# First expert layer stored by slot, its weighted sum and norm made inside the linear attention, and the weight split moved beside the experts

## The edit

The first expert layer writes its result tiles in slot order, with a plain store from the SyncE queue, in place of GpSimd's scatter. Its combine stage is gone: inside the linear attention GpSimd gathers the two result rows of each token (four gathers per image), VectorE adds them with their weights and computes the norm's statistics of that image, and ScalarE computes its factors. The split of the second layer's weights moves from the linear attention to the first experts, wholly on GpSimd, one piece after every fourth slot tile. The GpSimd loops are unrolled and take their row numbers straight from the routing tables, so that VectorE's copies of them are gone in both expert layers. The second layer still scatters by token and has its combine stage.

```diff
+        self.by_slot = not self.split
+        if self.by_slot:
+            self.slots = k.sb(f"{tag}_slots", [P, self.TOP, TILES], U32)
+        rows = self.SLOT_TILES * P if self.by_slot else TOK * self.TOP
+        self.y_dram = nc.dram_tensor(f"{tag}_results", [rows, C], F32, kind="Internal").ap()
...
-    def high(self, act):
-        def body(at, first, last):
-            act.wait_ge(self.loaded[at.b], 16 * (at.round + 1))
-            self.nc.scalar.activation(self.piece(self.moe.w_high, at), self.raw[:, at.b, :],
-                                      ACT.Copy).then_inc(self.high_ready, 1)
-        return body
...
+    def load(self, sp, j):
+        if j >= 2:
+            sp.wait_ge(self.low_ready, j - 1)
+        sp.dma_start(self.raw[:, j % 2, :], self.piece(self.dram, j)).then_inc(self.loaded[j % 2], 16)
+    def divide(self, pool, j):
+        raw, high = self.raw[:, j % 2, :], self.piece(self.moe.w_high, j)
+        pool.wait_ge(self.loaded[j % 2], 16 * (j // 2 + 1))
+        self.nc.gpsimd.tensor_copy(high, raw).then_inc(self.high_ready, 1)
+        pool.wait_ge(self.high_ready, j + 1)
+        self.nc.gpsimd.tensor_tensor(self.piece(self.moe.w_low, j), raw, high, ALU.subtract).then_inc(self.low_ready, 1)
...
-            def add_output(at, first, last):
-                pool.wait_ge(heads_ready, at.n + 3)
-                t = T[:, bass.ds(2 * at.n, 2), :]
-                nc.gpsimd.tensor_tensor(t, t, heads[:, at.b], ALU.add).then_inc(tok_ready, 1)
-            pipeline(pool, [(0, add_output), (0, split.low(pool))], N, 2)
+            def gather(m, t):
+                if m >= 4 and t == 0:
+                    pool.wait_ge(ys_read, m - 3)
+                for c in range(moe.TOP):
+                    nc.gpsimd.indirect_dma_start(
+                        ys[:, m % 4, t, c, :], None, moe.y_dram,
+                        bass.IndirectOffsetOnAxis(ap=moe.slots[:, c, 2 * m + t:2 * m + t + 1],
+                                                  axis=0)).then_inc(ys_in[m % 4], 16)
+            def add_output(n):
+                pool.wait_ge(heads_ready, n + 3)
+                t = T[:, 2 * n:2 * n + 2, :]
+                nc.gpsimd.tensor_tensor(t, t, heads[:, n % 2], ALU.add).then_inc(tok_ready, 1)
+            for m in range(2):
+                for t in range(2):
+                    gather(m, t)
+            for m in range(N + 5):
+                if m + 2 < N:
+                    for t in range(2):
+                        gather(m + 2, t)
+                if m >= 5:
+                    add_output(m - 5)
...
-            norm_on_scalar(act)
+            nc.scalar.preload_act_table_set("natural_log_exp_and_others")
...
+            def norm_factors(at, first, last):
+                act.wait_ge(var_ready, at.n + 1)
+                nc.scalar.activation(log_var[:], mean_var[:, at.b4, :, 1], ACT.Ln, bias=top.eps5[:]).then_inc(log_ready, 1)
+                act.wait_ge(log_ready, at.n + 1)
+                nc.scalar.activation(rstd[:, at.b4, :], log_var[:], ACT.Exp, scale=-0.5).then_inc(rstd_ready, 1)
+                act.wait_ge(rstd_ready, at.n + 1)
+                for t in range(2):
+                    ins = nc.scalar.activation(shift[:, at.b4, t:t + 1], neg_mean[:, at.b4, t:t + 1], ACT.Copy,
+                                               scale=rstd[:, at.b4, t:t + 1])
+                ins.then_inc(ln_ready, 1)
             def normed(at, first, last):
+                act.wait_ge(ln_ready, at.n + 1)
                 act.wait_ge(xT_ps, at.n + 1)
                 for t in range(2):
-                    tile = 2 * at.n + t
                     ins = nc.scalar.activation(
-                        xn[:, at.b, t, :], T[:, bass.ds(tile, 1), :].rearrange("p t c -> p (t c)"), ACT.Identity,
-                        bias=shift[:, bass.ds(tile, 1)], scale=top.ln_rstd[:, bass.ds(tile, 1)])
+                        xn[:, at.b, t, :], T[:, bass.ds(2 * at.n + t, 1), :].rearrange("p t c -> p (t c)"), ACT.Identity,
+                        bias=shift[:, at.b4, t:t + 1], scale=rstd[:, at.b4, t:t + 1])
...
-            pipeline(act, [(-2, normed), (-1, transposed), (0, parts), (1, split.high(act))], N, 2)
+            pipeline(act, [(-1, transposed), (0, parts), (-3, norm_factors), (-2, normed)], N, 4)
...
-            norm_on_vector(dve)
-            nc.vector.scalar_tensor_tensor(shift[:], top.ln_mean[:], -1.0, top.ln_rstd[:], ALU.mult,
-                                           ALU.mult).then_inc(shift_ready, 1)
...
+            def moe_output(at, first, last):
+                of_tile = lambda t: T[:, bass.ds(2 * at.n + t, 1), :].rearrange("p t c -> p (t c)")
+                dve.wait_ge(ys_in[at.b4], 16 * 2 * moe.TOP * (at.round + 1))
+                for c in range(moe.TOP):
+                    for t in range(2):
+                        ins = nc.vector.scalar_tensor_tensor(
+                            of_tile(t), ys[:, at.b4, t, c, :], moe.weight[:, c, bass.ds(2 * at.n + t, 1)], of_tile(t),
+                            ALU.mult, ALU.add)
+                    ins.then_inc((first_added, ys_read)[c], 1)
+                    dve.wait_ge((first_added, ys_read)[c], at.n + 1)
+                for t in range(2):
+                    ins = nc.vector.bn_stats(stats[:, t, :], of_tile(t))
+                ins.then_inc(stats_ready, 1)
+                dve.wait_ge(stats_ready, at.n + 1)
+                for t in range(2):
+                    ins = nc.vector.bn_aggr(mean_var[:, at.b4, t, :], stats[:, t, :])
+                ins.then_inc(aggregated, 1)
+                dve.wait_ge(aggregated, at.n + 1)
+                nc.vector.tensor_scalar(neg_mean[:, at.b4, :], mean_var[:, at.b4, :, 0], -1.0, None,
+                                        ALU.mult).then_inc(var_ready, 1)
...
-                nc.vector.tensor_tensor(kv[:, at.b, 0:C], SUM(at.b)[:, 0:C], own[:, 0:C], ALU.mult)
-                nc.vector.tensor_scalar(kv[:, at.b, C:], own[:, C:], SUM(at.b)[:, C:], None,
-                                        ALU.mult).then_inc(sum_ready, 1)
+                nc.vector.tensor_tensor(kv[:, at.b, :], SUM(at.b), own[:], ALU.mult).then_inc(sum_ready, 1)
...
-            pipeline(dve, [(2, normalise), (0, features), (1, sums), (3, statistics)], N, 2)
+            pipeline(dve, [(2, normalise), (0, features), (1, sums), (-3, moe_output), (3, statistics)], N, 4)
...
+            if moe.by_slot:
+                nc.vector.tensor_copy(moe.slots[:], slot[:])
...
-                wait_apart(pool, xg_ps, at.n + 1, passed)
-                wait_apart(pool, from_ready, at.n + 1, passed)
+            def gather(n):
+                pool.wait_ge(xg_ps, n + 1)
                 nc.gpsimd.indirect_dma_start(
-                    xg[:, at.b4, :], None, moe.xn_dram,
-                    bass.IndirectOffsetOnAxis(ap=from_row[:, at.b4, :], axis=0)).then_inc(gathered[at.b4], 16)
-            def scatter(at, first, last):
-                wait_apart(pool, to_ready, at.n + 1, passed)
-                wait_apart(pool, y_ready, at.n + 3, passed)
+                    xg[:, n % 4, :], None, moe.xn_dram,
+                    bass.IndirectOffsetOnAxis(ap=moe.gather[:, n:n + 1], axis=0)).then_inc(gathered[n % 4], 16)
+            def scatter(n):
+                pool.wait_ge(y_ready, n + 3)
                 nc.gpsimd.indirect_dma_start(
-                    moe.y_dram, bass.IndirectOffsetOnAxis(ap=to_row[:, at.b4, :], axis=0),
-                    y[:, at.b4, :], None, bounds_check=TOK * moe.TOP - 1,
-                    oob_is_err=False).then_inc(scattered[at.b4], 16)
-            pipeline(pool, [(-3, gather), (2, scatter)], SLOT_TILES)
+                    moe.y_dram, bass.IndirectOffsetOnAxis(ap=moe.scatter[:, n:n + 1], axis=0),
+                    y[:, n % 4, :], None, bounds_check=TOK * moe.TOP - 1,
+                    oob_is_err=False).then_inc(scattered[n % 4], 16)
+            for step in range(-3, SLOT_TILES + 2):
+                if step + 3 < SLOT_TILES:
+                    gather(step + 3)
+                if step >= 2 and not moe.by_slot:
+                    scatter(step - 2)
+                if split and step >= 2 and step % 4 == 2 and step // 4 < split.pieces:
+                    split.divide(pool, step // 4)
             for b in range(4):
                 pool.wait_ge(scattered[b], 16 * ((SLOT_TILES - b + 3) // 4))
+        if moe.by_slot:
+            @block.sync
+            def _(sp):
+                for n in range(SLOT_TILES):
+                    if split and n % 4 == 0 and n // 4 < split.pieces:
+                        split.load(sp, n // 4)
+                    sp.wait_ge(y_ready, n + 3)
+                    sp.dma_start(moe.y_dram[n * P:(n + 1) * P, :], y[:, n % 4, :]).then_inc(scattered[n % 4], 16)
...
-                nc.vector.tensor_copy(to_row[:, at.b4, :], moe.scatter[:, bass.ds(at.n, 1)]).then_inc(to_ready, 1)
...
-            moe = Moe(nc, Kit(nc, layer), 256, "d")
```

(84 more changed lines are left out.)

## The computation

```python
t = t + softmax_attention(layer_norm(t))
t = t + L2_ffn(layer_norm(t))          # 8 experts, 2 per token, hidden 256   ("d")
t = t + L3_attn(layer_norm(t))         # linear attention, 8 heads of 16      ("e")
t = t + L3_ffn(layer_norm(t))          # 8 experts, 2 per token, hidden 512   ("f")

def L2_ffn(x):                         # L3_ffn is the same with other sizes
    topv, topi = top_k(x @ router, 2);  w = softmax(topv)
    return sum(w[c] * (silu(x @ gate[topi[c]]) * (x @ up[topi[c]])) @ down[topi[c]] for c in (0, 1))

def L3_attn(x):                        # per image and head
    Q, K, v = elu(x @ Wq.T) + 1, elu(k) + 1, v
    KV = K.T @ v;  Z = 1 / (Q @ K.sum(tokens) + 1e-6)
    return (Q @ KV) * Z
```

## Baseline

| what | us |
|---|---|
| median of 3 runs (lowest, highest) | 994.52 (993.87, 998.93) |
| the profiled execution's own time | 993.87 |
| its span | 992.1 |
| experts d: last scatter issued at | 575.5 |
| combine d: load of the results issued, first sum, last statistics end | 581.18, 584.85, 604.65 |
| linear attention: first instruction, last statistics end | 604.90, 681.91 |
| route f: first instructions | 682.93 |
| TensorE busy in 398 to 575 (177 us), clock | 146.38, 0.99 |
| TensorE busy in 605 to 680 (75 us), clock | 49.95, 0.89 |
| ScalarE, VectorE, GpSimd busy in 605 to 680 | 53.32, 49.05, 30.74 |
| two BATCH_NORM_STATS2 of an image (linear attention) | 0.47 |
| split of one weight piece: high part on ScalarE, low part on GpSimd | 0.63, 1.27 |

### Its profile

The page is one execution under the profiler, slowest core; times in us unless marked ns, Lnnn a source line. Parts: engine busy times, 40 slices in busy tenths (PEclk is TensorE's granted clock), DMA queues, the critical chain, the costliest instruction groups (busy, mean ns, idle before and its releaser), DMA issues. The chain is left out here.

```text
span 992.1 us, 20257 instructions
## 1 busy us (share of the span) xinstructions
PE 768.4 (77%) x4782; PEld 562.7 (57%) x4783; DVE 533.5 (54%) x1705; ACT 474.3 (48%) x1149; POOL 480.4 (48%) x507
## 2 busy tenths in 40 slices
PE   3796969899898838888888713776389999999970
PEld 1575946666665626444444402554268888888860
DVE  6587935776764475333333345777664433333436
ACT  2894426677774324343443344773244444444434
POOL 5000456667661002777777732443015666666744
PEclk9899877999996756999999965997559999999995
DMA  2000000000000410111111140122201111111117
GB/s 95 1 0 21 1 1 1 1 0 0 0 2 1 167 47 15 47 50 50 49 50 48 46 173 29 54 65 95 106 11 34 42 41 42 41 44 39 45 24 254
DMA packets 24311, 45.39 MB, mean 46 GB/s; under 512 B 7315, under 2 KB 12891, under 8 KB 23888
## 3 DMA queue, kind: packets, MB, share of 16 engines
q1 hardware_dynamic: 15184, 27.20, 8.0%
q0 software_dynamic: 9088, 17.72, 6.2%
HBM read 30.21 MB, written 15.60 MB: 46 GB/s over the span
## 5 line engine op out<-in xcount | busy, mean ns | idle before, releaser
L1056 DVE TENSOR_REDUCE negmax<-ps 128x2 f32<-128x512 f32 x128 | 82.6, 688 | 60.5 <-PE ps L892 59.7
L1733 POOL DMA_INDIRECT f_xg<-f_normed,f_from_row x71 | 69.2, 975 | 81.2 <-DVE f_from_row L1857 58.8
L1733 POOL DMA_INDIRECT d_xg<-d_normed,d_from_row x71 | 69.3, 976 | 79.6 <-DVE d_from_row L1857 58.8
L1817 ACT ACTIVATE f_silu<-ps 128x512 f32<-128x512 f32 x71 | 42.5, 598 | 127.2 <-PE ps L1785 127.2
L1740 POOL DMA_INDIRECT f_results<-f_y,f_to_row x71 | 71.9, 1012 | 57.4 <-issue 28.4
L1851 DVE TENSOR_TENSOR f_xgT_low<-ps,f_xgT 128x128 fp32r<-128x128 f32 x71 | 20.7, 292 | 133.6 <-ACT f_xgT L1821 133.6
L799 ACT ACTIVATE prob<-ps 128x512 f32<-128x512 f32 x128 | 69.6, 598 | 44.4 <-PE ps L911 44.4
L1740 POOL DMA_INDIRECT d_results<-d_y,d_to_row x71 | 71.7, 1010 | 25.5 <-issue 19.4
L1779 PE MATMUL ps<-d_w_in,d_xgT 128*128 x142 | 77.8, 630 | 3.6 <-ACT d_xgT L1821 1.5
L1800 PE MATMUL ps<-f_w_out,f_hT 128*128 x568 | 75.2, 275 | 0.6 <-DVE f_y L1845 0.6
L1800 PEld LDWEIGHTS ps<-f_w_out,f_hT 128*128 128x128 f32 x568 | 69.0, 192 | 1.0 <-issue 0.8
(11 more groups left out here) (360 smaller groups left out, 2073.4 us busy)
## 6 DMA issues: line engine op xcount, KB each, us to landing
d_ys<-d_results SPq DMA_DIRECT2D x8, 512.0 KB, 6.6
raw_weights<-in_f_in SPq DMA_DIRECT2D x16, 256.0 KB, 2.7
f_ys<-f_results SPq DMA_DIRECT2D x8, 512.0 KB, 6.5
X<-in_x SPq DMA_DIRECT2D x4, 512.0 KB, 5.7
d_normed<-X SPq DMA_DIRECT2D x8, 256.0 KB, 2.3
d_w_in<-in_d_in SPq DMA_DIRECT2D x1, 2048.0 KB, 7.7
f_normed<-X SPq DMA_DIRECT2D x8, 256.0 KB, 2.0
f_w_out<-in_f_out SPq DMA_DIRECT2D x1, 2048.0 KB, 7.9
```

The source lines that it names most:

```text
L1056: nc.vector.tensor_reduce(negmax[:, :, h // HG, col:col + 1], ps[:, 2 + h % 2, :].rearrange("p (t k) -> p t k", t=2), AX_X, ALU.max, negat ...
L1733: nc.gpsimd.indirect_dma_start(xg[:, at.b4, :], None, moe.xn_dram, bass.IndirectOffsetOnAxis(ap=from_row[:, at.b4, :], axis=0)).then_inc(g ...
L1817: nc.scalar.activation(silu[:, at.b, :], GATE(at.b), ACT.Silu).then_inc(silu_ready, 1)
```

## Expected

It took a closed circle of TensorE, ScalarE and VectorE to bound the linear attention, GpSimd about level with TensorE in the first experts, and TensorE the second: 994.5 - 39 + 58, rounded down to 1011 us, range 990 to 1032.

## Timing with the edit

Slower: a run takes 6.2% more time than it did.

The changed kernel takes 1053.35 us (median of 10 runs, 1045.64 to 1058.16), against 993.7 us for the kernel before beside it: a ratio of 1.0621, 95% interval 1.0576 to 1.0666. It is slower by 60 us; the profiled execution (1059.32 us, span 1057.6 us) is 65.5 us longer in its span.

| stretch | before, us | after, us |
|---|---|---|
| to the first gather of experts d | 386.0 | 384.4 |
| experts d: first gather to last result copied | 386.0 to 574.1: 188.1 | 384.4 to 560.0: 175.6 |
| from there to the first load of route f | to 682.9: 108.8 | to 744.9: 184.9 |
| route f, to the first gather of experts f | to 736.8: 53.9 | to 801.1: 56.2 |
| from there to the end of the span | 255.3 | 256.5 |

The account below looks back on a forecast made before the run.

Parts of the forecast that it names:

- Slower, by the circle: Linear attention's image loop: TensorE, ScalarE and VectorE wait on each other in turn; slower by over 0.5%, chance 0.74.
- One link: Image loop: ScalarE's exponentials of image s+1 release VectorE's features, behind which VectorE starts the sum of s+4.
- 39 us saved in the experts: First experts: without scatters GpSimd needs 2.0 us per tile, about level with TensorE; at 2.05 us, 71 tiles save 39 us.
- 9.0 us per turn: Linear attention's image loop: one turn of the closed circle takes 9.0 us per image; thirteen full turns are 117 us.
- From the transpose to the last exponential: Term of the turn in the image loop: transpose to last exponential, 3.0 us.
- The sum had 0.7 us for this and the handovers: Term of the turn in the image loop: handovers and a lower TensorE clock, together 0.7 us.
- features and sums: Term of the turn in the image loop: VectorE's features and sums, 0.7 us.
- The weighted sum and its statistics: Term of the turn in the image loop: weighted sum 1.64 us and statistics, together 2.8 us.
- Barrier and setup, filling, drain: Around the circle's thirteen turns: barrier and setup 7 us, filling 23, the last images and drain 18.
- The way to the other side: Image loop: engines overlap across images, GpSimd's 6.1 us per image sets the pace; about 974 us; faster by over 0.5%: 0.13.
- a growth of 19 us (58 less 39): Whole kernel: last scatter to route f grows 58 us, from 107 to 165 us; first experts save 39 us.

## Looking back

### Why the prediction failed on the size

The main cause of the slowdown is a closed circle of waits in the linear attention's image loop. At step s ScalarE makes the norm factors of image s+3 before it norms image s+2. It therefore waits for a sum that VectorE begins only behind the features of image s, and those need TensorE's products and ScalarE's exponentials of the same step. TensorE in turn transposes s+2 before it projects s+1. So every image pays the sum of one pass through three engines, 10.09 us, while none of them is busy half of the time. Making the same factors one step later, with no work added or removed, shortened the stretch from the last expert result to the next routing from 184.9 to 129.2 us. The kernel took 990.63 us, beside 990.57 us for the kernel before on that chip: the ratio fell from 1.0621 to 1.0001.

Point by point:

- *Slower, by the circle.* The direction and the mechanism were right: the prediction named a closed circle through the three engines, and put the kernel at 1011 us, range 990 to 1032. The measured 1053.35 us lies above the range. One link was another: the exponentials that were to release VectorE's features are ready 0.87 us before it comes to them; it is held by the heads of an earlier image.
- *39 us saved in the experts: the step that failed.* It was taken that GpSimd, relieved of the scatters, needs four gathers and one weight split per four tiles, 2.0 us per tile. The saving measured 12.5 us (188.1 to 175.6 us), 26.5 us less. The gathers (1.25 us each, 1.3 assumed) and the split (2.1 us from its cast to the next gather, 2.7 assumed) cost no more than was assumed; what was left out is that the SyncE queue issues the load of each raw weight piece only behind the store before it, while GpSimd runs tiles ahead of the stores and reaches the split first. It waited 47.6 us in fifteen places, with the next gathers stuck behind the wait. With the loads issued four tiles earlier the experts took 146.9 us, a saving of 41 us, which is the predicted size, and the kernel 1025.33 us. The diff showed this: a wait of GpSimd on a load, and a load placed in the order of another engine's results.
- *9.0 us per turn.* It measured 10.09 us, 14 us over thirteen turns. Two terms were too small. From the transpose to the last exponential 3.0 us were read from the last image of the old loop; it took 4.56 us (640.38 to 644.94). At the end of the same stage, where the circle is open, it took 3.03 us (727.97 to 731.00), and the products for keys and values went from 1.91 to 1.03 us: TensorE, idle over 5 us of each turn, made them at its 1.2 GHz level (granted clock 0.50 over 640.38 to 644.54), and at 2.4 GHz when it was fed without that wait (1.00 over 727.97 to 731.00). The sum had 0.7 us for this and the handovers. The Trainium skill's "TensorE: Matmul & The Clock Gate", section "What's actually happening", says that the lower clock is the default and activity releases it; the trace agrees, with a granted clock of 0.65 in the circle's stretch against 0.97 in the experts ahead of it. The second term is features and sums: 0.7 us assumed, 1.41 us measured (644.94 to 646.35), since VectorE first finishes the heads of image s-2, for which TensorE's product ends at 644.54. The weighted sum and its statistics were put too high, 2.8 us for a measured 2.42 (646.35 to 648.77).
- *Barrier and setup, filling, drain.* These were put at 48 us and came to 53.8 us: 31.2 us from the last result to the circle's first transpose (560.0 to 591.16) and 22.6 us from the circle's end to the next routing (722.32 to 744.9).
- *The way to the other side.* It was that GpSimd's gathers and addition set the pace, 6.1 us per image, for 974 us. The change as made does not reach it. With the factors one step later and the loads early the kernel took 968.75 us, close to it but by another way, and the closeness is luck: the circle of TensorE and ScalarE that was left set a turn of 5.9 to 6.0 us, and GpSimd, which needed 5.66 us per image, held nobody up.

The errors add up: 26.5 us in the experts, 14 in the turns, 5.8 in filling and drain and 3.5 behind the linear attention (route f 2.3, all behind it 1.2), less 1.8 because the old stretch measures 108.8 us and not 107, are 48 us. The terms of the prediction made a growth of 19 us (58 less 39), and the stretches from the experts to the end grew by 67.1; ahead of them the profiled execution was 1.6 us shorter.

### What to carry to other kernels

When work is put into a software pipeline, follow each engine's program order and the semaphores once around: a stage that waits for something of its own step, ahead of work that the next step needs, closes a circle, and the loop then costs the sum of the engines instead of the slowest one; a lag one step larger can open it. Then look for the next circle: here one of TensorE and ScalarE was left, at 5.9 us per image, while GpSimd's work beside it, at 5.66 us, looked like the limit and was not. Wherever an engine that runs ahead waits for a load, see which queue issues the load and behind what: here the loads issued four tiles earlier took away all 47.6 us of waiting for them, and 28.7 us of the stage. (The Trainium skill's "DMA: Bandwidth & Descriptors", section "Rules for kernel authors", advises to issue a transfer early and to wait for it late; these runs agree.) Price a chain with durations from a stretch where TensorE is fed as sparsely as it will be: 4.56 us here where the old loop's last image showed 3.0.

### What the runs showed that was not expected

- A gather costs GpSimd nearly the same in an unrolled loop that reads its row numbers from the table (953 ns on average, then 0.30 us before the next) as in a rolled one with row numbers copied to a buffer (975 ns and 0.3 us); the unrolling saved almost nothing per gather.
- The end of the linear attention's block costs more than before. The last statistics end at 739.86 us and the routing's first instruction starts at 744.88, 5.0 us; in the kernel before it was 1.0 us (681.91 to 682.93). With the factors later it is 5.0 us too (672.93 to 677.96). That GpSimd's unrolled program is the reason was not tried.
